# Context handed over already transposed; product loads and output stores shared by two engines

### What is the reference?

```python
x = x + xattn(layernorm(x), ctx_1024, Wq, Wk, Wv, Wo, bo)      # x, ctx_1024: (16, 128, 128) f32
#   q = x @ Wq ; k = context @ Wk ; v = context @ Wv ; softmax(q k^T / 8) v @ Wo + bo
x = x + ffn(layernorm(x), gate, W1, b1, W2, b2)
#   raw_gate = softmax(x @ gate) ; the 3 largest of 16, divided by their sum, weigh the experts
#   expert e: relu(x @ W1[e] + b1[e]) @ W2[e] + b2[e]          # W1: (16, 128, 256)
```

### Which lines change?

The context is transposed in its last two axes on the host, so that its load lands as the projections want it; the 16 transposes by TensorE and the context's half of ScalarE's copies are gone. The two context buffers are released by the projection of v instead of by the transpose. The loads of even groups stay with SyncE; those of odd groups go to ScalarE, behind its tile steps. Each of the two reads all its twelve limits before its first load, and waits on the scatters in another order. Each then stores the sums of its own groups.

```diff
         def load_c(eng, b, p):
-            eng.dma_start(c_sb[p][:, :], ctx_in[bass.ds(b, 1), :, :].rearrange("a n d -> (a n) d")).then_inc(c_in[p], 16)
+            eng.dma_start(cT[p][:, :], ctx_in[bass.ds(b, 1), :, :].rearrange("a d n -> (a d) n")).then_inc(c_in[p], 16)
...
-        def load_product(eng, g):
-            eng.dma_start(prod_sb[:, fin(g), :, :],
-                          results[g * FIN * N * TOP_K:(g + 1) * FIN * N * TOP_K, :].rearrange(
-                              "(b n k) d -> n b k d", b=FIN, k=TOP_K)).then_inc(y_in[g], 16)
+        def load_products(eng, first):
+
+            eng.wait_ge(limit_step, 12)
+            bounds = []
+            for g in range(first, NF, 2):
+                bounds.append((eng.value_load(limit[0:1, g, 0:1], min_val=16, max_val=16 * 4),
+                               eng.value_load(limit[0:1, g, 1:2], min_val=16, max_val=16 * 4),
+                               eng.value_load(limit[0:1, g, 2:3], min_val=16, max_val=16 * 3)))
+            for g in range(first, NF, 2):
+                low, high, last = bounds[g // 2]
+                for j in bufs[BUFS // 2:BUFS - 1]:
+                    eng.wait_ge(y_out[j], high)
+                eng.wait_ge(y_out[BUFS - 1], last)
+                for j in bufs[:BUFS // 2]:
+                    eng.wait_ge(y_out[j], low)
+                eng.dma_start(prod_sb[:, fin(g), :, :],
+                              results[g * FIN * N * TOP_K:(g + 1) * FIN * N * TOP_K, :].rearrange(
+                                  "(b n k) d -> n b k d", b=FIN, k=TOP_K)).then_inc(y_in[g], 16)
+
+        def store_sums(eng, first):
+            for g in range(first, NF, 2):
+                eng.wait_ge(sum_ready, g + 1)
+                eng.dma_start(out_v[:, fin(g), :], x1[:, fin(g), :]).then_inc(out_done, 16)
...
                 if live(i + 2):
-                    if is_step(i, 0):
-                        sp.wait_ge(t_c0, 1)
-                    else:
-                        sp.wait_ge(t_xc, i + 1)
+                    sp.wait_ge(t_v, i + 1)
                     load_c(sp, i + 2, p)
...
-            sp.wait_ge(limit_step, 12)
-            for g in range(NF):
-                low = sp.value_load(limit[0:1, g, 0:1], min_val=16, max_val=16 * 4)
-                high = sp.value_load(limit[0:1, g, 1:2], min_val=16, max_val=16 * 4)
-                last = sp.value_load(limit[0:1, g, 2:3], min_val=16, max_val=16 * 3)
-                for j in bufs:
-                    sp.wait_ge(y_out[j], low if j < BUFS // 2 else high if j < BUFS - 1 else last)
-                load_product(sp, g)
+            load_products(sp, 0)
+            store_sums(sp, 0)
             for j in bufs:
                 sp.wait_ge(y_out[j], 16 * len(range(j, TILES, BUFS)))
             sp.wait_ge(out_done, 16 * NF)
...
             for s in range(7, TILES + LAG2):
                 tile_step(s)
-            for g in range(NF):
-                act.wait_ge(sum_ready, g + 1)
-                act.dma_start(out_v[:, fin(g), :], x1[:, fin(g), :]).then_inc(out_done, 16)
+            load_products(act, 1)
+            store_sums(act, 1)
...
                 pe.wait_ge(xn1_ready, b + 1)
-                nc.tensor.transpose(t_ps[:, 0:N], xn1[p][:, :], ident[:, :])
-                pe.wait_ge(c_in[p], 8 * (b - p) + 16)
-                nc.tensor.transpose(t_ps[:, N:2 * N], c_sb[p][:, :], ident[:, :]).then_inc(t_xc, 1)
+                nc.tensor.transpose(t_ps[:, 0:N], xn1[p][:, :], ident[:, :]).then_inc(t_x, 1)
...
             def project_k(b, p):
-                project(wk_sb, k_ps, p, 1, t_k)
+                pe.wait_ge(c_in[p], 8 * (b - p) + 16)
+                project(wk_sb, k_ps, cT[p], t_k)
...
-        a = np.ascontiguousarray(inputs[name])
+        a = np.asarray(inputs[name])
+        a = np.ascontiguousarray(a.transpose(0, 2, 1) if name == "ctx_1024" else a)
```

More of the change, by code:

```diff
@@ L100, in xattn_moe @@
         two = range(2)
-        c_sb = [sb(f"c_sb{p}", [P, D]) for p in two]
         xn1 = [sb(f"xn1{p}", [P, D]) for p in two]
@@ L193, in xattn_moe @@
         xn2 = [sb(f"xn2{p}", [P, D]) for p in two]
-        xcT = [sb(f"xcT{p}", [P, 2, N]) for p in two]
+        xT = [sb(f"xT{p}", [P, N]) for p in two]
+        cT = [sb(f"cT{p}", [P, N]) for p in two]
         v = [sb(f"v{p}", [P, HID]) for p in two]
@@ L268, in xattn_moe @@
         xbo_ready = sem("xbo_ready")
-        t_c0 = sem("t_c0")
-        t_xc = sem("t_xc")
+        t_x = sem("t_x")
         t_q = sem("t_q")
@@ L281, in xattn_moe @@
         t_lg = sem("t_lg")
-        c0_ready = sem("c0_ready")
-        xcT_ready = sem("xcT_ready")
+        xT_ready = sem("xT_ready")
         qT_ready = sem("qT_ready")
@@ L616, in _, with bring_xT @@
             act.dma_start(wv_sb[:, :], wv).then_inc(wv_in, 16)
-            def bring_xcT(b, p):
-                act.wait_ge(t_xc, b + 1)
-                nc.scalar.copy(xcT[p][:, :, :], t_ps[:, 0:2 * N].rearrange("p (a n) -> p a n", a=2)).then_inc(xcT_ready, 1)
+            def bring_xT(b, p):
+                act.wait_ge(t_x, b + 1)
+                nc.scalar.copy(xT[p][:, :], t_ps[:, 0:N]).then_inc(xT_ready, 1)
             def bring_q(b, p):
@@ L664, in step @@
                 if live(i - 1) and live(i + 1):
-                    bring_xcT(i + 1, 1 - p)
+                    bring_xT(i + 1, 1 - p)
                 if live(i - 3):
@@ L699, in bring_x2T @@
                 nc.scalar.copy(xn2T[b % 2][:, :], t_ps[:, 0:N]).then_inc(xn2T_ready, 1)
-            act.wait_ge(t_c0, 1)
-            nc.scalar.copy(xcT[0][:, 1, :], t_ps[:, N:2 * N]).then_inc(c0_ready, 1)
             act.wait_ge(zeroed, 2)
             nc.scalar.copy(filling[:, HALF:E + IDLE, 0:DEST], zero[:, :, None].to_broadcast([P, E + IDLE - HALF, DEST])).then_inc(filling_ready, 1)
-            act.wait_ge(t_xc, 1)
-            nc.scalar.copy(xcT[0][:, 0, :], t_ps[:, 0:N]).then_inc(xcT_ready, 1)
+            bring_xT(0, 0)
             bring_k(0, 0)
@@ L710, in _ @@
             bring_v(0, 0)
-            bring_xcT(1, 1)
+            bring_xT(1, 1)
             pipeline(step)
@@ L759, in normalise1 @@
                 if live(b - 2):
-                    dve.wait_ge(t_xc, b - 1)
+                    dve.wait_ge(t_x, b - 1)
                 nc.vector.tensor_scalar(xn1[p][:, :], x_sb[:, bass.ds(b, 1), :].rearrange("p a d -> p (a d)"),
@@ L1173, in transposes, with project @@
                 pe.wait_ge(xn1_ready, b + 1)
-                nc.tensor.transpose(t_ps[:, 0:N], xn1[p][:, :], ident[:, :])
-                pe.wait_ge(c_in[p], 8 * (b - p) + 16)
-                nc.tensor.transpose(t_ps[:, N:2 * N], c_sb[p][:, :], ident[:, :]).then_inc(t_xc, 1)
-            def project(w, to, p, which, done):
+                nc.tensor.transpose(t_ps[:, 0:N], xn1[p][:, :], ident[:, :]).then_inc(t_x, 1)
+            def project(w, to, moving, done):
                 for c in range(HC):
-                    last = nc.tensor.matmul(to[:, c, :], w[:, c * P:(c + 1) * P], xcT[p][:, which, :],
+                    last = nc.tensor.matmul(to[:, c, :], w[:, c * P:(c + 1) * P], moving[:, :],
                                             start=True, stop=True)
@@ L1184, in project_q @@
             def project_q(b, p):
-                pe.wait_ge(xcT_ready, b + 1)
-                project(wq_sb, q_ps, p, 0, t_q)
+                pe.wait_ge(xT_ready, b + 1)
+                project(wq_sb, q_ps, xT[p], t_q)
             def project_k(b, p):
-                project(wk_sb, k_ps, p, 1, t_k)
+                pe.wait_ge(c_in[p], 8 * (b - p) + 16)
+                project(wk_sb, k_ps, cT[p], t_k)
             def project_v(b, p):
@@ L1194, in project_v @@
                     pe.wait_ge(v_ready, b)
-                nc.tensor.matmul(v_ps[:, :], xcT[p][:, 1, :], wv_sb[:, :], start=True, stop=True).then_inc(t_v, 1)
+                nc.tensor.matmul(v_ps[:, :], cT[p][:, :], wv_sb[:, :], start=True, stop=True).then_inc(t_v, 1)
             def transpose_probs(b, p, g, to, ready, bank_out, done):
@@ L1234, in transpose_xn2 @@
                 if live(b + 3):
-                    pe.wait_ge(xcT_ready, b + 4)
+                    pe.wait_ge(xT_ready, b + 4)
                 nc.tensor.transpose(t_ps[:, 0:N], xn2[b % 2][:, :], ident[:, :]).then_inc(t_x2, 1)
@@ L1335, in _ @@
             keep_busy(4)
-            pe.wait_ge(c_in[0], 16)
-            nc.tensor.transpose(t_ps[:, N:2 * N], c_sb[0][:, :], ident[:, :]).then_inc(t_c0, 1)
             keep_busy(5)
-            pe.wait_ge(c0_ready, 1)
             pe.wait_ge(wk_in, 16)
@@ L1342, in _ @@
             pe.wait_ge(xn1_ready, 1)
-            nc.tensor.transpose(t_ps[:, 0:N], xn1[0][:, :], ident[:, :]).then_inc(t_xc, 1)
+            nc.tensor.transpose(t_ps[:, 0:N], xn1[0][:, :], ident[:, :]).then_inc(t_x, 1)
             pe.wait_ge(wq_in, 16)
```

### Where does the old version spend its time?

The page is one execution under the profiler, slowest core; times in us unless marked ns, Lnnn a source line. Parts: engine busy times, 40 slices in busy tenths (PEclk is TensorE's granted clock), DMA queues, the critical chain, the costliest instruction groups (busy, mean ns, idle before and its releaser), DMA issues.

```text
span 240.0 us, 6189 instructions
## 1 busy us (share of the span) xinstructions
PE 208.1 (87%) x1778; PEld 178.1 (74%) x1778; DVE 177.7 (74%) x700; ACT 161.6 (67%) x608; POOL 139.9 (58%) x184
## 2 busy tenths in 40 slices
PE   7979899999999999999995778999999999996000
PEld 7758778888888888888874666889899999985000
DVE  3378999988889888898999778665555555556930
ACT  5398679898898988989877355566666666664000
POOL 5401342455665557655566777777777777777730
PEclk9999999999999999999999999999999999999555
DMA  6920997123311223140114611556656451143770
GB/s 208 244 87 13 318 344 175 36 77 92 91 49 53 80 89 90 46 143 25 35 36 103 143 49 45 222 145 160 162 146 171 134 168 65 55 119 115 214 223 22
DMA packets 31712, 28.74 MB, mean 120 GB/s; under 512 B 4176, under 2 KB 29136, under 8 KB 31296
## 3 DMA queue, kind: packets, MB, share of 16 engines
q1 hardware_dynamic: 23584, 17.58, 27.1%
q0 software_dynamic: 3696, 8.40, 9.9%
q10 hardware_dynamic: 4400, 2.38, 3.6%
HBM read 17.90 MB, written 10.44 MB: 118 GB/s over the span
## 4 chain that ended last, share of the span: by engine, by line
PE 64%; DVE 13%; DMA 5%; ACT 5%; POOL 5%; issue 4%; SPq 1%; POOLq 1%; DVEq 0%
PE s_ps L1217 5%; PE q_ps L1180 5%; PE s_ps L1265 5%; PE o_ps L1245 5%; PE k_ps L1180 5%; PE q_ps L1272 5%; PE o_ps L1265 5%; PE k_ps L1272 4%; PE v_ps L1195 4%; PE oT_ps L1228 4%; ACT prob L637 4%; POOL results L582 2%; DVE smax L767 2%; PE oT_ps L1281 2%; PE v_ps L1281 2%
## 5 line engine op out<-in xcount | busy, mean ns | idle before, releaser
L541 POOL DMA_INDIRECT lists<-xrow,slot x48 | 54.6, 1137 | 39.8 <-DVE xrow L795 26.6
L582 POOL DMA_INDIRECT results<-yg,xt x63 | 60.5, 960 | 19.2 <-issue 11.9
L637 ACT ACTIVATE prob<-s_ps,nmax 128x128 f32<-128x128 f32 x128 | 45.3, 371 | 12.8 <-DVE nmax L771 12.8
L651 ACT ACTIVATE yg<-y_sb,xt 128x128 f32<-128x128 f32 x63 | 25.3, 402 | 28.9 <-DVE y_sb L829 28.9
L767 DVE TENSOR_REDUCE smax<-s_ps 128x4 f32<-128x512 f32 x32 | 22.0, 687 | 7.8 <-PE s_ps L1217 7.8
L637 ACT ACTIVATION_READ_ACCUMULATOR prob<-s_ps,nmax 128x1 f32 x128 | 26.8, 209 | 0.0
L1265 PE MATMUL s_ps<-w_sb,hidT 128*128 x144 | 22.6, 280 | 0.8 <-DVE y_sb L829 0.5
L1042 DVE TENSOR_TENSOR prob<-prob,rsum 128x512 f32<-128x512 f32 x32 | 22.1, 692 | 1.1
L1265 PEld LDWEIGHTS s_ps<-w_sb,hidT 128*128 128x128 f32 x144 | 19.0, 192 | 1.9 <-issue 1.6
L557 POOL TENSOR_TENSOR rstd<-ve,neg_half 128x1 f32<-128x1 f32 x16 | 9.6, 598 | 17.8 <-DVE ve L949 17.6
L1272 PE MATMUL q_ps<-w_sb,xtT 128*128 x64 | 19.2, 382 | 0.0
(11 more groups left out here) (192 smaller groups left out, 523.7 us busy)
## 6 DMA issues: line engine op xcount, KB each, us to landing
w_sb<-in_L_ffn_W SPq DMA_DIRECT2D x32, 128.0 KB, 2.5
xt<-lists SPq DMA_DIRECT2D x63, 65.0 KB, 2.1
prod_sb<-results SPq DMA_DIRECT2D x8, 384.0 KB, 3.4
b_sb<-in_L_ffn_b SPq DMA_DIRECT2D x1, 2048.0 KB, 9.5
b_sb<-in_L_ffn_b SPq DMA_DIRECT2D x1, 1024.0 KB, 14.1
out<-x ACTq DMA_DIRECT2D x8, 128.0 KB, 2.1
results<-yg,xt POOLq DMA_INDIRECT x63, 2.4
lists<-filling ACTq DMA_DIRECT2D x1, 975.0 KB, 11.4
```

What stands on the lines that cost most here:

```text
L541: pool.indirect_dma_start(lists, bass.IndirectOffsetOnAxis(ap=slot[b % 2][:, k:k + 1], axis=0), xrow[b % ROWS][:, k, :], None).then_inc(li ...
L582: pool.indirect_dma_start(results, bass.IndirectOffsetOnAxis(ap=xt[s][:, DEST:DEST + 1].bitcast(I32), axis=0), yg[j][:, :], None).then_inc ...
L637: last = nc.scalar.activation(prob[p][:, g, c, :], s_ps[g][:, c, :], ACT.Exp, bias=nmax[p][:, g, c:c + 1], scale=SCALE, accum_out=psum_row ...
L651: nc.scalar.activation(yg[k % BUFS][:, :], y_sb[k % 2][:, :], ACT.Copy, scale=xt[k][:, GATE:GATE + 1]).then_inc(yg_ready, 1)
```

### How long did it take before?

| | before |
|---|---|
| time, median of 3 runs | 241.53 us (241.24 to 243.12) |
| the profiled execution | 241.7 us, its span 240.0 us |
| granted TensorE clock, mean | 0.963 |
| busy: PE, DVE, ACT, POOL | 87%, 74%, 67%, 58% |
| PE busy in 0 to 10, 10 to 148, 148 to 218, 218 to 240 us | 7.98, 128.95, 69.53, 1.65 us |

### What happened to the run time?

Change in run time: +1.1%.

| | before | after |
|---|---|---|
| time, median of 4 runs each | 242.15 us (241.24 to 243.12) | 245.0 us (244.31 to 245.45) |
| ratio after to before | | 1.0114, 95% interval 1.0062 to 1.0167 |
| the profiled execution | 241.7 us, its span 240.0 us | 245.01 us, its span 243.3 us |
| last sum of VectorE ends | 234.5 us | 240.9 us |
| from there to the end of the span | 5.4 us (239.96 less 234.52) | 2.4 us |

The account below looks back on a forecast made before the run. TensorE was taken to bound attention and queues the tail. With the attention gain already included, the last sum ends 5.6 us later: 241.5 + 5.6 = 247.1 us, between 244.3 and 249.3, with chance 0.88 for slower by over 1%.

Parts of the forecast that it names:

- the mechanism that delays the sums: Tail: ScalarE's twelve reads hold the load of group 1 until 227.4; VectorE, adding in order, idles; last sum 5.6 us later.
- the attention gain: Attention, TensorE busy throughout from 60 to 120 us: sixteen context transposes of 0.11 us removed, about 1.8 us gained.
- The transposes give 1.8 us, and everything behind moves forward by it.: Attention: sixteen transposes at 0.11 us leave TensorE's line; tiles, scatters and ScalarE's last tile work come about 1.8 us earlier.
- Twelve reads at 0.65 us, from 219.1 to 226.9.: Tail, ScalarE's queue: limit reads after its last tile work; load of group 1 at 227.4, the last near 230.1.
- The last sum near 240.1.: Tail, VectorE: group 1 lands about 231.0, then seven groups at 1.3 us, 9.1 us; 5.6 us later than 234.5.
- The last store and the close stay as they are.: End of kernel: time after the last sum unchanged, so the sums' 5.6 us add fully to 241.5, giving 247.1 us.
- The way to the other side: reads that cost nothing, sums without a break, and 236.3 us.: Tail: ScalarE's reads cheap or under tile work, sums from 218.7 to 229.3; faster by over 1% had chance 0.05.
- The forecast's 244.5 us for reads of 0.43 us: Tail, ScalarE's queue: the half-way case between free reads and full-cost reads, about 244.5 us.

### Why the prediction came out as it did

The main cause of the slower kernel is twelve reads of limits (how many scatters must have landed before a group may be loaded) in ScalarE's queue, between its last tile work and its first load of products. They take 7.1 us (221.0 to 228.1), so the products of group 1, the first that ScalarE loads, land at 232.0 and VectorE, which sums the eight groups in order, has seven left at that time, 8.9 us of work. Two runs show it: with the same reads done twice the changed kernel took 252.1 us instead of 245.0, and with the reads moved to just ahead of each load it took 241.0 us. With the loads and stores changed alone and the context as before, the loss is there in full (ratio 1.0115, interval 1.0072 to 1.0158).

The sums ended 6.4 us later, but the time rose by only 2.8 us, because the kernel before ended with 3 us of slack behind its last store.

The prediction said 247.1 us, between 244.3 and 249.3; it measured 245.0. The direction was as forecast, and so was the mechanism that delays the sums. The size of the attention gain and the end of the kernel were not. The call of slower by over 1% came out narrowly: the ratio is 1.0114, and its interval (1.0062 to 1.0167) reaches below 1%. Of its terms:

- *The transposes give 1.8 us, and everything behind moves forward by it.* Too large. A step went from 7.52 to 7.43 us, 0.09 and not 0.11, and from first to last scores the gain is 1.0 us: in the steps near 28 and 36 us TensorE waits for VectorE, and with the context changed alone these waits grew from 0.90 and 0.75 us to 1.01 and 0.85, by just what the transpose gave; the last step, which also has such waits, gave nothing. That change alone had a ratio of 0.9934 (0.9892 to 0.9976), so 0.6 to 2.6 us, and 0.9 to 1.5 us between runs of like clock. In the profiled execution of the changed kernel the gain doesn't show at all: its first scores came 0.8 us late, and TensorE's clock was at the lower level for 3.4 us near 134 us, which also happened to kernels that still transpose.
- *Twelve reads at 0.65 us, from 219.1 to 226.9.* A read took 0.59 us on ScalarE's queue. They began at 221.0, as the gain above was missing, and ended at 228.1. The load of group 1 went out at 228.7 (forecast 227.4), the last at 231.7 (forecast 230.1).
- *The last sum near 240.1.* It ended at 240.9. A group took 1.27 us and not 1.3.
- *The last store and the close stay as they are.* This step failed, and it is the largest miss: 3 us too much. From the last sum to the end of the span were 5.4 us before and 2.4 after. The forecast took 240.0 minus 234.5 as the price of a store and a close, but 3 us of it were slack: the closing drain of GpSimd's queue, the instruction behind its last scatter, ended at 239.8, 3.2 us after the last store had landed. By the forecast's own sum, 241.5 + 5.6 less these 3.0 is 244.1, just below its range; the attention gain that was missing in the changed kernel, less what the shorter reads and sums gave back, put the last sum 0.8 us later than forecast. So two misses partly cancelled, and it is in part luck that the time lies inside the range.
- *The way to the other side: reads that cost nothing, sums without a break, and 236.3 us.* The reads weren't free, and the 236.3 us had the same fault at the end. The forecast's 244.5 us for reads of 0.43 us lies near the measured time only by chance, as a read took 0.59. With the reads taken off the path of SyncE's loads (all 24 ahead, the sums ending 1.8 us earlier) the kernel took 242.2 us beside 242.45 before. With only the last seven scatters left out, which write rows that nobody reads, and sums no earlier, it took 238.9. So as long as GpSimd's queue ends near 239.8, a faster chain of sums doesn't show in the time.

The Trainium skill says, on the page DMA: Bandwidth & Descriptors, section Issuing engines are not separate DMA queues, that transfers started by several engines share the same 16 DMA engines, and that starting them on several at once saves only the issuing queue's time. The rows agree: the loads from ScalarE's queue, issued 1.0 us apart, took 4.8 us to land by the median of the page of the profile, those of SyncE, issued far apart, 3.4; and the issue itself was 0.37 us on either. The dear part of the queue's work was the reads and not the issue.

What stays open: the share of the context's gain that reaches the end in the changed kernel isn't settled. The changed kernel took 245.0 us, and with the loads and stores changed alone 245.8, with runs spread over 1.1 and 3.5 us. What the 9.2 us from the last scatter to the end of GpSimd's drain depend on wasn't tried either.

### What carries over to other kernels?

Work that is moved "ahead" in an engine's program is only ahead in time if the engine's queue gets there early: SyncE's reads at 188 us were free, the same reads on ScalarE, behind tile work that ended at 221 us, cost their full 7.1 us. Before a tail is priced, look at how each queue closes, not only at the last store: compare the end of every engine's closing drain, and the time from the last piece of the chain to the end of the span. A later step is free up to that slack, and an earlier one is worth nothing until the queue that holds the slack is shortened.

### What did the runs show of the hardware?

- GpSimd's closing drain ended 9.2 us after its last indirect scatter in the kernel before, in the changed one and in five of the six others, and 8.7 us after it with seven scatters fewer. No wait of the program showed this end: in the kernel before SyncE had passed its waits for all scatters and stores by 236.6 us, and the drain ended at 239.8. For comparison, a store issued by ScalarE landed in 2.1 us there, by the median of the page of the profile.
- A read of one value into a register took 0.59 us of ScalarE's queue in the changed kernel, 0.27 to 0.38 us of it the load (the medians of its three lines), and the rest register operations and gaps. On SyncE's queue it took 0.65 us in the last group of the kernel before and 0.57 us in the changed one (eleven reads between 187.7 and 194.0).
- TensorE's granted clock fell to 1.2 GHz for 3.4 us (6.8 in one run) between about 128 and 138 us in six of eight profiled executions, of kernels with and without the transposes. In the changed kernel TensorE had waited for VectorE just before (1.3, 0.5 and 1.1 us); in the kernel before it had waited as long, and the clock stayed at 2.4 GHz. So these waits alone don't tell when it falls. Windows from 134 to 138 us, the kernel before and then the changed one:

```profile
134.00:138.00 4.00, 3.68 (x26) 3.00 (x26) 3.38 (x19) 1.27 (x5) 3.19 (x4) 1.00 0.66 148
```

```profile
134.00:138.00 4.00, 3.96 (x19) 3.69 (x20) 2.13 (x10) 0.71 (x3) 3.04 (x4) 0.57 0.59 135
```

  The stretch from the transposition of rows at 134 us to the next wait for VectorE took 6.0 us there (134.04 to 140.04), and 4.3 us at 2.4 GHz (134.32 to 138.66): 1.7 us. This fits the spread of the runs of one kernel: of 25 runs of the kernel before, the 8 with a mean clock of 0.963 or more took 241.1 to 241.9 us, the 17 others 242.0 to 244.4. What makes the rest of that spread isn't shown.
